# Writing the last tree's slot rows in two halves, the y half ahead of the Taylor output

## The chip, the cores and the metric

The kernel runs on one core of one Trainium2 chip. The metric is the device time of one execution in microseconds, as the median of several runs. One further execution was profiled; all rows below come from it.

## The reference, cut to what matters

The input x has 8 batches of 512 tokens with 128 features. With `xn` the layer norm of x, the output is

```
x + taylor_attention(xn) + ffn(xn)
ffn:  xn' = (xn - mean) / sqrt(std + 1e-5)
      q, k, v = tree_q(xn'), tree_k(xn'), tree_v(xn')
      y = xn' + softmax(q k^T / sqrt(128)) v          # per batch
      return y + tree_f(y)
```

`tree_*` is a hard-routed feed-forward layer: each token walks a binary tree of depth 8 by the signs of dot products, and the leaf that it reaches has its own two small matrices (128 to 16 to 128) and biases. Tree f uses GELU, the others ReLU. `taylor_attention` is a linear attention of 8 heads, whose keys and queries are expanded to second order; it ends in a projection that is added to x.

## The kernel before, in words

**Sorting.** The upper five levels of a tree give one of 32 groups. The tokens of a tree are sorted by group into slots in DRAM: 63 tiles of 128 slots, where each group begins on a new tile, so that a tile needs one group's weights. VectorE works out each token's slot (`slots_of`, L720 to L731), and POOL scatters token rows to DRAM by indirect DMAs of one tile (128 rows) each. Leaves are then worked on in 21 trios of three tiles (`all_leaves`).

**Tree f.** Its slot row (`slots_f`) has 257 words: y (128), x plus y plus the Taylor output (128), and the token's number. In SBUF the same row is `token_rows`: `xn_all` is overwritten by y once that is known (`keep_y`, L1149), and `x_all` gets y added (L905) and later the Taylor output (`add_to_x`, L778, which raises `t_added`). POOL scatters the 32 tiles at L538. For the last two batches (`EARLY` = 6 and up) it first waits for `t_added` of that batch, since the Taylor attention of these two runs after the softmax stage (`taylor(EARLY)` and `taylor(BATCH - 1)` on all engines).

**Loading.** SP waits for all 32 scatters, then runs a loop over trios: `load` (L377) fetches the first 128 words of 384 slots into one of two buffers `rows`, and L382 fetches the other 129 into `base_rows`. A `rows` buffer is free when TensorE has transposed the trio that was in it (`rows_tr`).

**Leaves.** TensorE (`all_leaves`, after `t_added` of all batches) runs, for trio k: transposes of the rows (`leaf_rows_t`, L1424), which ScalarE copies back (L1085, L1086); hidden (L1441 bias, L1442 weights), which VectorE masks by leaf (L829 to L838); transposes of the masked hidden values (L1454, L1457), to which ScalarE applies GELU (L1092) while VectorE spreads the leaf bits (L858); result (L1474, L1475). Work of different trios is woven together on TensorE: the transposes of trio k+1 stand between the tiles of hidden k, tile by tile, and those of hidden values between the tiles of result. At the start trios 0 and 1 are transposed, then hidden 0 runs, then hidden 1 with the transposes of trio 2 between its tiles. On VectorE the order is mask 0, mask 1, then for each k: L858 of k, mask k+2, and the sum of k (`add_base`, L849), which adds the base rows to the result.

**Output.** POOL waits for each sum and scatters its three tiles to their tokens (L545). Sum k waits for the output DMAs of trio k-2, because there are two result buffers. On each engine the order of instructions is written out by hand, with semaphores between engines; nothing is reordered.

Of the kernel before, what the change touches and what calls it, by code (L numbers as in the profile page):

```python
# [16 lines left out]
FP32 = mybir.dt.float32  # L17
BF16 = mybir.dt.bfloat16
I32 = mybir.dt.int32
ACT = mybir.ActivationFunctionType  # L20
ALU = mybir.AluOpType
AXIS = mybir.AxisListType

P = 128
D = 128
BATCH, SEQ = 8, 512
TOKENS = BATCH * SEQ
TILES = TOKENS // P
TPB = SEQ // P
# [12 lines left out]
SLOTS = SLOT_TILES * P  # L42
ZERO_COLS = 672
PIECES_F, ZERO_PARTS_F = 6, 112
TRIO = 3
TRIOS = SLOT_TILES // TRIO
# [6 lines left out]
QKV = 3  # L53
# [10 lines left out]

EARLY = BATCH - 2
SPANS = 2
assert all((h * FEAT) // P == h and ((h + 1) * FEAT - 1) // P == h + 1 for h in range(PACK))


def build(nc, x, w1, w2, bias, wroot, nbroot, turns, wqkv, gamma, wout, out):  # L70
    def sb(name, shape, dt=FP32):
        return nc.alloc_sbuf_tensor(name, shape, dt)
# [5 lines left out]
    slots = [nc.dram_tensor(f"slots_{r}", (SLOTS, D), FP32, kind="Internal").ap() for r in range(QKV)]  # L78
    sorted_out = [nc.dram_tensor(f"sorted_out_{r}", (SLOTS, D), FP32, kind="Internal").ap() for r in range(QKV)]

    slots_f = nc.dram_tensor("slots_f", (SLOTS, 2 * D + 1), FP32, kind="Internal").ap()
    bias_parts = nc.dram_tensor("bias_parts", (PARTS, TREES * BIAS_LEN), BF16, kind="Internal").ap()


    token_rows = sb("token_rows", [P, TILES, 2 * D + 1])
    xn_all = token_rows[:, :, 0:D]
    x_all = token_rows[:, :, D:2 * D]
    token_id = token_rows[:, :, 2 * D:2 * D + 1].bitcast(I32)
    unused_row = sb("unused_row", [P, 2 * D + 1])
    eye = sb("eye", [P, P])  # L90
    eye_bf = sb("eye_bf", [P, P], BF16)
    before = sb("before", [P, P], BF16)
# [32 lines left out]
    dest_f = sb("dest_f", [P, TILES, 1], I32)  # L125
# [111 lines left out]
    def bank(n, cols=512, banks=1):  # L237
# [11 lines left out]
        "t_qtr", "t_featT", "t_state_acc", "t_state", "t_stateT_tr", "t_stateT", "t_out", "t_attnT", "t_back", "t_attn",  # L249
        "t_attn_tr", "t_attn_T", "t_proj", "t_added",  # L250
        "q_in", "a_tr", "a_qT", "a_kT", "a_score", "a_max", "a_exp", "a_expT_tr", "a_expT_dve", "a_expT_act", "a_pv", "a_y",
        "a_ykeep", "a_ytr", "a_yT",
        "a_logit", "a_bits", "a_z", "zeroed_f", "zeros_made", "unused_ready", "turns_ready", "ones_again")}
    two = {n: [sem(f"{n}_{b}") for b in range(2)] for n in (
        "x_in", "r_tr", "r_xT", "r_logit", "r_bits", "rank", "picked", "rank_f", "picked_f",
# [7 lines left out]
    def turn_of(r, it, k):  # L263

        return (r * TRIOS + k) % 2, (r * TRIOS + k) // 2 + it
# [74 lines left out]
    with nc.Block() as block:  # L340


        @block.sync
        def _(sp):
            for half in range(2):
                mine = slice(half * TILES // 2, (half + 1) * TILES // 2)
                sp.dma_start(x_all[:, mine, :], x.rearrange("(t p) d -> p t d", p=P)[:, mine, :]).then_inc(two["x_in"][half], 16)
            sp.dma_start(wroot_sb[:, :], wroot).then_inc(s["root_in"], 16)
            sp.dma_start(threshold[:, :], nbroot.broadcast_to([P, TREES * GROUPS])).then_inc(s["root_in"], 16)
            sp.dma_start(limit[:, :], nbroot.rearrange("o n -> n o")[0:NODES, :]).then_inc(s["root_in"], 16)  # L350
            sp.dma_start(turns_raw[:, :], turns).then_inc(s["root_in"], 16)
            sp.dma_start(wqkv_raw[:, :], wqkv).then_inc(s["attn_w_in"], 16)
            sp.dma_start(gamma_sb[:, :], gamma).then_inc(s["attn_w_in"], 16)
            sp.dma_start(wout_sb[:, :], wout).then_inc(s["attn_w_in"], 16)


            sp.wait_ge(two["x_in"][1], 16)
            sp.wait_ge(s["zeros_made"], 1)
            for r in range(QKV):
                clear_slots(sp, r)  # L360
            w1_v, w2_v, _, _ = weights(0)
            sp.wait_ge(s["dest_ready"], BATCH)
            sp.dma_start(w1_v, w1[0], max_dma_last_dim=8192).then_inc(w_in[0], 16)
            sp.wait_ge(s["t_q"], EARLY)
            sp.dma_start(w2_v, w2[0], max_dma_last_dim=8192).then_inc(w_in[0], 16)

            def load_rows(r):

                src, base = (slots[r], None) if r < QKV else (slots_f[:, 0:D], slots_f[:, D:2 * D + 1])
                src = src.rearrange("(n t p) d -> n p t d", p=P, t=TRIO)  # L370
                sp.wait_ge(scattered[r], 16 * TILES)

                def load(it, k):
                    b, turn = turn_of(r, it, k)
                    sp.wait_ge(two["rows_tr"][b], turn)
                    n = it * 2 + k
                    sp.dma_start(rows[b][:, :, :], src[n] if isinstance(n, int) else  # L377
                                 src[bass.ds(n, 1), :, :, :].rearrange("a p t d -> p (a t) d")).then_inc(two["rows_in"][b], 16)
                    if r == QKV:
                        sp.wait_ge(two["base_in"][b], (it + k // 2) * 16)  # L380
                        src_b = base.rearrange("(n t p) d -> n p t d", p=P, t=TRIO)
                        sp.dma_start(base_rows[:, bass.ds(n * TRIO, TRIO), :], src_b[n] if isinstance(n, int) else  # L382
                                     src_b[bass.ds(n, 1), :, :, :].rearrange("a p t d -> p (a t) d")).then_inc(
                                         two["base_in"][b], 16)

                with sp.Fori(0, TRIOS // 2) as it:
                    load(it, 0)
                    load(it, 1)
                load(0, TRIOS - 1)

            for r in range(QKV):
                load_rows(r)

            sp.wait_ge(s["q_in"], 16 * TILES)
            with sp.Fori(0, BATCH // 2) as it:
                for b in range(2):
                    sp.wait_ge(s["a_tr"], it * 2)
                    sp.dma_start(stage[b][:, :, :], q_all[:, bass.ds((it * 2 + b) * TPB, TPB), :]).then_inc(
                        two["q_staged"][b], 16)


            sp.wait_ge(s["a_logit"], BATCH)
            sp.wait_ge(s["a_z"], BATCH)
            sp.wait_ge(s["a_ykeep"], BATCH)
            w1_v, w2_v, _, _ = weights(QKV)
            sp.dma_start(w1_v, w1[QKV], max_dma_last_dim=8192).then_inc(w_in[QKV], 16)
            sp.dma_start(w2_v, w2[QKV], max_dma_last_dim=8192).then_inc(w_in[QKV], 16)
            load_biases(sp, QKV)
            load_rows(QKV)


        @block.gpsimd
        def _(pool):
            count = {"base": 0, "per": 0, "turn": None, "n": 0}
            step = link(pool, s["pool_step"], count)
            step(nc.gpsimd.memset(unused_row[:, :], 0.0))
            nc.gpsimd.iota(unused_row[:, 2 * D:2 * D + 1].bitcast(I32), pattern=[[0, 1]], base=TOKENS,
                           channel_multiplier=0).then_inc(s["unused_ready"], 1)
            nc.gpsimd.iota(token_id, pattern=[[P, TILES], [0, 1]], base=0, channel_multiplier=1).then_inc(s["consts"], 1)
            nc.gpsimd.memset(ones_bf[:, :], 1.0).then_inc(s["consts"], 1)  # L420
            step(nc.gpsimd.memset(eye[:, :], 0.0))
# [111 lines left out]
            for t in range(TILES):  # L533
                if t % TPB == 0:
                    pool.wait_ge(s["dest_ready_f"], t // TPB + 1)
                if t // TPB >= EARLY and t % TPB == 0:
                    pool.wait_ge(s["t_added"], t // TPB + 1)
                pool.indirect_dma_start(slots_f, bass.IndirectOffsetOnAxis(ap=dest_f[:, t, :], axis=0),  # L538
                                        token_rows[:, t, :], None).then_inc(scattered[QKV], 16)

            for n in range(TRIOS):
                b, _ = turn_of(QKV, 0, n)
# [6 lines left out]
                b, _ = turn_of(QKV, 0, n)  # L549
                pool.wait_ge(two["out_done"][b], 16 * TRIO * ((TRIOS + 1 - n) // 2))  # L550

        CONSTS = 9


        @block.vector
        def _(dve):
# [223 lines left out]
            def taylor(i, first=False, last=False):  # L780
                keep_state(i)
                if not first:
                    over_weights(i - 1)
                if i is EARLY:
                    for b in range(2):
                        slots_of(step, 1, onehot_f, dest_f, "_f", 1, b)
                if not last:
                    key_products(dve, V, i + 1)
                if i is EARLY:
                    for b in range(2):  # L790
                        slots_of(step, 1, onehot_f, dest_f, "_f", 2, b)
                    for b in range(2):
                        slots_of(step, 1, onehot_f, dest_f, "_f", 3, b)
                add_constant(i, 0)
                if 1 <= i <= BATCH // 2:
                    pick(2 * i - 2)
                    pick(2 * i - 1)
                if not first:
                    add_to_x(i - 1)
                if not last:  # L800
                    query_products(dve, V, i + 1)
                add_constant(i, 1)
# [155 lines left out]
        def _(act):  # L958
# [106 lines left out]
            def clear_unused(piece):  # L1065

                act.dma_start(slots_f.rearrange("(a p k) d -> a p k d", a=PIECES_F, p=ZERO_PARTS_F)[bass.ds(piece, 1)].rearrange(
                    "a p k d -> p (a k) d"), unused_row[0:ZERO_PARTS_F, :].unsqueeze(1).broadcast_to(
                        [ZERO_PARTS_F, SLOTS // PIECES_F // ZERO_PARTS_F, 2 * D + 1])).then_inc(s["zeroed_f"], 16)

            act.wait_ge(s["unused_ready"], 1)
            for piece in range(EARLY - 2, PIECES_F):
# [601 lines left out]
```

## Time and profile before

| | |
|---|---|
| median of three runs | 657.14 us (656.81 to 661.45) |
| profiled execution | 654.88 us |
| its span, first to last instruction | 652.9 us |
| TensorE matmuls busy, share of span | 540.4 us, 83% |
| VectorE | 402.7 us, 62% |
| POOL | 361.6 us, 55% |
| ScalarE | 272.1 us, 42% |

Starts are microseconds from the span's start. The f tree takes the last part: its slots are scattered from 488 to 544 us, its leaves run from 547 to 637 and its output is scattered from 559 to 642. In the profile PE is TensorE's matmuls, PEld its weight loads, DVE VectorE, ACT ScalarE, POOL GpSimd, and SPq the issue of DMAs by SP. "L538" is line 538 of the kernel. The time in brackets behind a row is how long the engine stood idle before it, with what ended that.

### The profile page before, as it was taken

Reading aid. Unit: us, or ns where it says so; the run is one execution under the profiler, and the core shown is the slowest. Engines: PE = TensorE matmul, PEld = TensorE weight load, DVE = VectorE, ACT = ScalarE, POOL = GpSimd, SP = SyncE. Lnnn points to the kernel's source line nnn. Section 1 sums busy time; section 2 is a strip of 40 time slices with the busy share of each in tenths; the row PEclk is TensorE's granted clock in tenths of the full one; section 3 lists DMA queues with packets and bytes.
Section 4 is the critical chain, followed back from the end, with each engine's and each line's share of the span. In section 5 each row is a group of like instructions: output and inputs, shape, how many; then the busy total and the mean of one; then the engine's idle time right before and its main releaser. Section 6 shows DMA issues by size and latency. Waiting matters only on the chain.

```text
span 652.9 us, 14721 instructions
## 1 busy us (share of the span) xinstructions
PE 540.4 (83%) x4430; PEld 448.5 (69%) x4430; DVE 402.7 (62%) x1254; ACT 272.1 (42%) x684; POOL 361.6 (55%) x435
## 2 busy tenths in 40 slices
PE   0665999998888999899999989999868864888870
PEld 0344676866678999799999858788755633777760
DVE  5979299999335666466667625665785521646640
ACT  1252555664324554354455455655604321322210
POOL 8170007777788762887330057774577621567772
PEclk9896999999968999899999979999968885979975
DMA  7998045555539985998665432221064204635400
GB/s 243 401 379 193 2 86 130 138 134 190 203 105 242 275 264 155 242 283 245 166 174 142 134 89 63 76 86 37 2 267 136 96 33 134 163 100 140 131 8 0
DMA packets 98904, 99.34 MB, mean 152 GB/s; under 512 B 10101, under 2 KB 83346, under 8 KB 98048
## 3 DMA queue, kind: packets, MB, share of 16 engines
q1 hardware_dynamic: 51696, 46.96, 22.9%
q0 software_dynamic: 13648, 30.32, 15.9%
q10 hardware_dynamic: 33504, 21.27, 12.8%
q8 instruction: 39, 0.64, 0.4%
q14 instruction: 17, 0.14, 0.1%
HBM read 49.85 MB, written 48.58 MB: 151 GB/s over the span
## 4 chain that ended last, share of the span: by engine, by line
PE 65%; DVE 10%; issue 8%; DMA 7%; POOL 4%; ACT 4%; SPq 0%; POOLq 0%; DVEq 0%; ACTq 0%
PE psum L1442 9%; PE psum L1475 8%; PE psum L1328 6%; DMA rows<-slots 5%; PE psum L1527 4%; PE psum L1547 4%; PE psum L1337 4%; POOL out L545 4%; PE psum L1424 4%; DVE arena L323 4%; PE psum L1457 3%; PE psum L1311 2%; PE psum L1534 2%; PE psum L1441 2%; PE psum L1474 2%
## 5 line engine op out<-in xcount | busy, mean ns | idle before, releaser
L461 POOL DMA_INDIRECT slots<-token_rows,dest x96 | 96.4, 1004 | 79.5 <-DVE dest L740 50.1
L1442 PE MATMUL psum<-arena,leaf_place 128*128 x504 | 116.9, 317 | 0.0
L1475 PE MATMUL psum<-arena,leaf_place 128*128 x504 | 116.4, 315 | 0.1
L472 POOL DMA_INDIRECT sort_then_gather<-sorted_out,dest x64 | 60.6, 947 | 70.6 <-DMA sorted_out<-leaf_place 47.4
L1424 PE MATMUL psum<-eye,rows 128*128 128x128 f32 x252 | 70.2, 286 | 18.7 <-DMA rows<-slots_f 11.9
L1475 PEld LDWEIGHTS psum<-arena,leaf_place 128*128 128x128 f32 x504 | 80.6, 201 | 4.3 <-issue 0.2
L545 POOL DMA_INDIRECT out<-leaf_place,arena x63 | 61.6, 979 | 38.5 <-DVE leaf_place L849 21.5
L1442 PEld LDWEIGHTS psum<-arena,leaf_place 128*128 128x128 f32 x504 | 80.0, 200 | 3.5
L323 DVE TENSOR_TENSOR arena<-arena 128x480 f32<-128x480 f32 (+14 forms) x210 | 72.3, 420 | 8.0 <-ACT arena L1018 7.8
L1092 ACT ACTIVATE leaf_place<-psum 128x384 f32<-128x384 f32 x84 | 41.2, 490 | 76.8 <-PE psum L1457 76.8
L1474 PE MATMUL psum<-arena,leafT 72*128 x252 | 57.4, 228 | 18.0 <-issue 13.5
L1457 PE MATMUL psum<-eye,leaf_place 128*128 128x128 f32 x252 | 70.8, 283 | 0.0
L829 DVE TENSOR_SCALAR low<-psum 128x21 bf16<-128x21 f32 x84 | 15.6, 185 | 71.9 <-PE psum L1442 71.6
L1441 PE MATMUL psum<-arena,hot 96*128 96x136 bf16 x252 | 58.0, 230 | 0.6 <-ACT leaf_place L1086 0.5
L1328 PEld LDWEIGHTS psum<-eye,arena 128*128 128x128 f32 (+1 forms) x320 | 36.8, 145 | 29.0 <-ACT arena L1029 12.2
L1328 PE MATMUL psum<-eye,arena 128*128 128x128 f32 (+1 forms) x320 | 48.7, 290 | 9.2 <-DVE arena L323 5.0
L1424 PEld LDWEIGHTS psum<-eye,rows 128*128 128x128 f32 x252 | 36.7, 148 | 21.2 <-issue 11.8
L858 DVE TENSOR_TENSOR leafT<-psum,own_tile 72x384 bf16<-72x384 bf16 x84 | 46.4, 552 | 5.9 <-PE psum L1457 4.2
L838 DVE TENSOR_TENSOR leaf_place<-psum,leaf 128x384 f32<-128x384 f32 x84 | 46.8, 557 | 2.9
L538 POOL DMA_INDIRECT slots_f<-token_rows,dest_f x32 | 32.5, 1017 | 25.5 <-DVE token_rows L778 12.4
L1029 ACT COPY arena<-psum 128x512 f32<-128x512 f32 (+1 forms) x64 | 35.6, 591 | 22.2 <-PE psum L1328 22.2
L888 DVE TENSOR_REDUCE negmax<-psum 128x1 f32<-128x512 f32 x32 | 22.1, 691 | 32.7 <-PE psum L1527 32.7
(219 smaller groups left out, 1173.1 us busy)
## 6 DMA issues: line engine op xcount, KB each, us to landing
slots<-arena SPq DMA_DIRECT2D x3, 4032.0 KB, 24.9
rows<-slots SPq DMA_DIRECT2D x63, 192.0 KB
sorted_out<-leaf_place ACTq DMA_DIRECT2D x63, 192.0 KB
slots_f<-unused_row ACTq DMA_DIRECT2D x6, 1349.2 KB
arena<-in_w SPq DMA_DIRECT2D x2, 2176.0 KB, 8.7
arena<-in_w POOLq DMA_DIRECT2D x16, 272.0 KB, 3.6
arena<-in_w SPq DMA_DIRECT2D x2, 2048.0 KB, 14.3
arena<-in_w POOLq DMA_DIRECT2D x16, 256.0 KB, 4.1
```

Of the source, the lines that this page charges most:

```text
L323: last = engine.tensor_tensor(of[:, :, at:at + n], of[:, :, 0:n], of[:, :, apart:DH], ALU.mult)
L461: pool.indirect_dma_start(slots[r], bass.IndirectOffsetOnAxis(ap=dest[:, t, r:r + 1], axis=0), xn_all[:, t, :], None).then_inc(scattered[r ...
L472: pool.indirect_dma_start(to, None, sorted_out[r], bass.IndirectOffsetOnAxis(ap=at[:, tile, r % QKV:r % QKV + 1], axis=0)).then_inc(done, 16)
L545: pool.indirect_dma_start(out, bass.IndirectOffsetOnAxis(ap=base_rows[:, n * TRIO + t, D:D + 1].bitcast(I32), axis=0), res[b][:, t, :], No ...
L838: V.tensor_tensor(hid[b], h[:, :, 0:HID].rearrange("p t (j l) -> p t j l", l=LW), leaf[:, :, :].unsqueeze(3).broadcast_to([P, TRIO, LPG, L ...
L1328: last = T.transpose(bank(1 + n % 2)[0:chunk.stop - chunk.start, t * P:(t + 1) * P], mine, eye[:, :])
L1424: last = T.transpose(bank(b)[:, t * P:(t + 1) * P], rows[b][:, t, :], eye[:, :])
L1441: T.matmul(to, hot[b][:, t:t + 1].broadcast_to([PARTS * GROUPS, P]), b1_v, start=True, stop=False)
L1442: last = T.matmul(to, rowsT[b][:, t * P:(t + 1) * P], w1_v[:, bass.ds(g * COLS, COLS)], start=False, stop=True)
L1457: last = T.transpose(bank(4)[:, t * P:(t + 1) * P], hid[b][:, t, :, :].rearrange("p j l -> p (j l)"), eye[:, :])
L1474: T.matmul(to, leafT[b][:, t, :], b2_v[:, bass.ds(g * D, D)], start=True, stop=False)
L1475: last = T.matmul(to, hidT[b][:, t * P:(t + 1) * P], w2_v[:, bass.ds(g * D, D)], start=False, stop=True)
```

## The change

The slot row of tree f becomes two halves of 129 words (`ROW`): y and one word of padding, then x and the token's number. `half_rows` is the same DRAM tensor seen as twice as many rows of half the width. The scatters of the six early batches stay whole. Of the two late batches, the y halves are scattered right behind, as soon as the slots are known, and the x halves after `t_added`, under a semaphore of their own (`based`). VectorE works out the half rows' numbers (2 x slot, 2 x slot + 1). SP loads the rows of trios 0 and 1 once all early rows and y halves have landed, then waits for `based`, and then alternates the base of trio n with the rows of trio n + 2, in straight code instead of a loop.

```diff
-    slots_f = nc.dram_tensor("slots_f", (SLOTS, 2 * D + 1), FP32, kind="Internal").ap()
+    slots_f = nc.dram_tensor("slots_f", (SLOTS, 2 * ROW), FP32, kind="Internal").ap()
+    half_rows = slots_f.rearrange("s (h c) -> (s h) c", h=2)
...
-    token_rows = sb("token_rows", [P, TILES, 2 * D + 1])
+    token_rows = sb("token_rows", [P, TILES, 2 * ROW])
...
+    half_at = sb("half_at", [P, (BATCH - EARLY) * TPB, 2], I32)
...
+            def load_base(n):
+                b, _ = turn_of(QKV, 0, n)
+                sp.wait_ge(two["base_in"][b], n // 2 * 16)
+                src = slots_f[:, ROW:2 * ROW].rearrange("(n t p) d -> n p t d", p=P, t=TRIO)
+                sp.dma_start(base_rows[:, n * TRIO:(n + 1) * TRIO, :], src[n]).then_inc(two["base_in"][b], 16)
...
-            load_rows(QKV)
+            sp.wait_ge(scattered[QKV], 16 * TILES)
+            load(QKV, 0, 0)
+            load(QKV, 0, 1)
+            sp.wait_ge(s["based"], 16 * TPB * (BATCH - EARLY))
+            for n in range(TRIOS):
+                load_base(n)
+                if n + 2 < TRIOS:
+                    load(QKV, 0, n + 2)
...
+            nc.gpsimd.memset(token_rows[:, :, D:ROW], 0.0).then_inc(s["consts"], 1)
...
-                if t // TPB >= EARLY and t % TPB == 0:
+                if t < EARLY * TPB:
+                    pool.indirect_dma_start(slots_f, bass.IndirectOffsetOnAxis(ap=dest_f[:, t, :], axis=0),
+                                            token_rows[:, t, :], None).then_inc(scattered[QKV], 16)
+                else:
+                    if t == EARLY * TPB:
+                        pool.wait_ge(s["halves_ready"], 1)
+                    pool.indirect_dma_start(half_rows, bass.IndirectOffsetOnAxis(ap=half_at[:, t - EARLY * TPB, 0:1], axis=0),
+                                            token_rows[:, t, 0:ROW], None).then_inc(scattered[QKV], 16)
+            for t in range(EARLY * TPB, TILES):
+                if t % TPB == 0:
                     pool.wait_ge(s["t_added"], t // TPB + 1)
-                pool.indirect_dma_start(slots_f, bass.IndirectOffsetOnAxis(ap=dest_f[:, t, :], axis=0),
-                                        token_rows[:, t, :], None).then_inc(scattered[QKV], 16)
+                pool.indirect_dma_start(half_rows, bass.IndirectOffsetOnAxis(ap=half_at[:, t - EARLY * TPB, 1:2], axis=0),
+                                        token_rows[:, t, ROW:2 * ROW], None).then_inc(s["based"], 16)
...
+                    dve.wait_ge(s["dest_ready_f"], BATCH)
+                    late = dest_f[:, EARLY * TPB:TILES, :]
+                    V.tensor_scalar(half_at[:, :, 0:1], late, 2.0, 0.0, ALU.mult, ALU.add)
+                    V.tensor_scalar(half_at[:, :, 1:2], late, 2.0, 1.0, ALU.mult, ALU.add).then_inc(s["halves_ready"], 1)
```

## Rows read from the trace of the kernel before

**Rows 1.** Stretches: us, busy time (instructions) of each engine, granted clock, DMA.
```profile
520.00:537.00 17.00, 12.86 (x101) 8.32 (x100) 4.11 (x7) 4.77 (x9) 3.98 (x5) 0.93 0.11 40
...
547.30:551.40 4.10, 3.72 (x17) 3.01 (x17) 0.00 (x0) 1.13 (x4) 0.00 (x0) 0.50 0.78 206
...
576.00:586.00 10.00, 7.06 (x38) 6.29 (x36) 4.32 (x15) 1.63 (x5) 6.16 (x7) 0.66 0.31 88
```

**Rows 2.** Chain of waits, 440 to 653 us: start, length, what.
```profile
541.11 2.56 DMA slots_f<-token_rows,dest_f
...
602.53 3.03 DMA out<-leaf_place,arena
```

**Rows 3.** Timeline of POOL: start, length, line, operation, idle before and its end.
```profile
497.61 1.24 POOL L538 DMA_INDIRECT slots_f<-token_rows,dest_f  x1 [0.30 <-issue]
...
529.16 0.96 POOL L538 DMA_INDIRECT slots_f<-token_rows,dest_f  x1 [9.02 <-DVE token_rows L778]
...
537.31 0.96 POOL L538 DMA_INDIRECT slots_f<-token_rows,dest_f  x1 [3.40 <-DVE token_rows L778]
...
541.11 0.96 POOL L538 DMA_INDIRECT slots_f<-token_rows,dest_f  x1 [0.30 <-issue]
558.90 1.00 POOL L545 DMA_INDIRECT out<-leaf_place,arena  x1 [16.84 <-DVE leaf_place L849]
...
579.57 0.98 POOL L545 DMA_INDIRECT out<-leaf_place,arena  x1 [1.69 <-DVE leaf_place L849]
...
641.20 0.98 POOL L545 DMA_INDIRECT out<-leaf_place,arena  x1 [0.30 <-issue]
```

**Rows 4.** Timeline of SP's queue, the issue of DMAs.
```profile
478.45 3.95 SPq L293 DMA_DIRECT2D arena<-bias_parts  x9
...
544.42 0.41 SPq L377 DMA_DIRECT2D rows<-slots_f  x1
545.14 0.41 SPq L382 DMA_DIRECT2D arena<-slots_f  x1
```

**Rows 5.** Timeline of TensorE, 547 to 584 us.
```profile
547.36 0.88 PE L1424 MATMUL psum<-eye,rows 128*128 128x128 f32 x3 [11.55 <-DMA rows<-slots_f]
...
551.87 0.27 PE L1424 MATMUL psum<-eye,rows 128*128 128x128 f32 x1
...
552.33 0.27 PE L1424 MATMUL psum<-eye,rows 128*128 128x128 f32 x1
...
555.62 0.23 PE L1474 MATMUL psum<-arena,leafT 72*128 x1 [0.29 <-ACT leaf_place L1092]
...
582.31 0.32 PE L1441 MATMUL psum<-arena,hot 96*128 96x136 bf16 x1
...
583.19 0.32 PE L1441 MATMUL psum<-arena,hot 96*128 96x136 bf16 x1
```

**Rows 6.** Timeline of VectorE, 483 to 579 us.
```profile
483.13 0.19 DVE L701 TENSOR_SCALAR tile_i<-psum 128x32 int32<-128x32 f32 x1 [0.28 <-PE psum L1248]
...
505.13 0.75 DVE L763 TENSOR_SCALAR leaf_place<-psum,state_one 128x512 f32<-128x512 f32 x1 [2.99 <-PE psum L1337]
...
529.58 0.75 DVE L763 TENSOR_SCALAR leaf_place<-psum,state_one 128x512 f32<-128x512 f32 x1 [1.20 <-PE psum L1337]
...
535.85 0.69 DVE L778 TENSOR_TENSOR token_rows<-token_rows,psum 128x512 f32<-128x512 f32 x1 [3.03 <-PE psum L1359]
...
557.54 0.56 DVE L849 TENSOR_TENSOR leaf_place<-psum,arena 128x384 f32<-128x384 f32 x1 [0.78 <-PE psum L1475]
...
578.22 0.56 DVE L849 TENSOR_TENSOR leaf_place<-psum,arena 128x384 f32<-128x384 f32 x1 [3.41 <-DMA out<-leaf_place,arena]
```

**Rows 7.** Timeline of ScalarE, the load of the GELU table.
```profile
553.68 1.28 ACT L1092 ACT_TABLE_LOAD   x1
```

**Rows 8.** Timeline of POOL at the kernel's start.
```profile
1.29 0.26 POOL L419 IOTA token_rows<- 128x32 int32 x1
...
4.86 1.15 POOL L443 CAST leaf_place<-leaf_place 128x1160 bf16<-128x1160 f32 x1 [0.34 <-DMA leaf_place<-in_bias]
```

More of the change, by code:

```diff
@@ L66 @@
 SPANS = 2
+ROW = D + 1
 assert all((h * FEAT) // P == h and ((h + 1) * FEAT - 1) // P == h + 1 for h in range(PACK))
@@ L79, in build @@
     sorted_out = [nc.dram_tensor(f"sorted_out_{r}", (SLOTS, D), FP32, kind="Internal").ap() for r in range(QKV)]
-    slots_f = nc.dram_tensor("slots_f", (SLOTS, 2 * D + 1), FP32, kind="Internal").ap()
+    slots_f = nc.dram_tensor("slots_f", (SLOTS, 2 * ROW), FP32, kind="Internal").ap()
+    half_rows = slots_f.rearrange("s (h c) -> (s h) c", h=2)
     bias_parts = nc.dram_tensor("bias_parts", (PARTS, TREES * BIAS_LEN), BF16, kind="Internal").ap()
-    token_rows = sb("token_rows", [P, TILES, 2 * D + 1])
+    token_rows = sb("token_rows", [P, TILES, 2 * ROW])
     xn_all = token_rows[:, :, 0:D]
-    x_all = token_rows[:, :, D:2 * D]
-    token_id = token_rows[:, :, 2 * D:2 * D + 1].bitcast(I32)
-    unused_row = sb("unused_row", [P, 2 * D + 1])
+    x_all = token_rows[:, :, ROW:ROW + D]
+    token_id = token_rows[:, :, ROW + D:2 * ROW].bitcast(I32)
+    unused_row = sb("unused_row", [P, 2 * ROW])
+    half_at = sb("half_at", [P, (BATCH - EARLY) * TPB, 2], I32)
     eye = sb("eye", [P, P])
@@ L251, in build @@
         "q_in", "a_tr", "a_qT", "a_kT", "a_score", "a_max", "a_exp", "a_expT_tr", "a_expT_dve", "a_expT_act", "a_pv", "a_y",
-        "a_ykeep", "a_ytr", "a_yT",
+        "a_ykeep", "based", "halves_ready", "a_ytr", "a_yT",
         "a_logit", "a_bits", "a_z", "zeroed_f", "zeros_made", "unused_ready", "turns_ready", "ones_again")}
@@ L365, in _, with load @@
             sp.dma_start(w2_v, w2[0], max_dma_last_dim=8192).then_inc(w_in[0], 16)
+            def load(r, it, k):
+                b, turn = turn_of(r, it, k)
+                sp.wait_ge(two["rows_tr"][b], turn)
+                n = it * 2 + k
+                src = (slots[r] if r < QKV else slots_f[:, 0:D]).rearrange("(n t p) d -> n p t d", p=P, t=TRIO)
+                sp.dma_start(rows[b][:, :, :], src[n] if isinstance(n, int) else
+                             src[bass.ds(n, 1), :, :, :].rearrange("a p t d -> p (a t) d")).then_inc(two["rows_in"][b], 16)
@@ L367, in load_rows @@
             def load_rows(r):
-                src, base = (slots[r], None) if r < QKV else (slots_f[:, 0:D], slots_f[:, D:2 * D + 1])
-                src = src.rearrange("(n t p) d -> n p t d", p=P, t=TRIO)
                 sp.wait_ge(scattered[r], 16 * TILES)
[L373 to L384, printed above, removed]
@@ L386, in load_rows @@
-                with sp.Fori(0, TRIOS // 2) as it:
-                    load(it, 0)
-                    load(it, 1)
-                load(0, TRIOS - 1)
+                with sp.Fori(0, TRIOS // 2) as it:
+                    load(r, it, 0)
+                    load(r, it, 1)
+                load(r, 0, TRIOS - 1)
+            def load_base(n):
[3 more added lines that the diff above has]
+                sp.dma_start(base_rows[:, n * TRIO:(n + 1) * TRIO, :], src[n]).then_inc(two["base_in"][b], 16)
@@ L416, in _ @@
             step(nc.gpsimd.memset(unused_row[:, :], 0.0))
-            nc.gpsimd.iota(unused_row[:, 2 * D:2 * D + 1].bitcast(I32), pattern=[[0, 1]], base=TOKENS,
+            nc.gpsimd.iota(unused_row[:, ROW + D:2 * ROW].bitcast(I32), pattern=[[0, 1]], base=TOKENS,
                            channel_multiplier=0).then_inc(s["unused_ready"], 1)
+            nc.gpsimd.memset(token_rows[:, :, D:ROW], 0.0).then_inc(s["consts"], 1)
             nc.gpsimd.iota(token_id, pattern=[[P, TILES], [0, 1]], base=0, channel_multiplier=1).then_inc(s["consts"], 1)
@@ L550, in _ @@
                 pool.wait_ge(two["out_done"][b], 16 * TRIO * ((TRIOS + 1 - n) // 2))
-        CONSTS = 9
+        CONSTS = 10
         @block.vector
@@ L1068, in clear_unused @@
                     "a p k d -> p (a k) d"), unused_row[0:ZERO_PARTS_F, :].unsqueeze(1).broadcast_to(
-                        [ZERO_PARTS_F, SLOTS // PIECES_F // ZERO_PARTS_F, 2 * D + 1])).then_inc(s["zeroed_f"], 16)
+                        [ZERO_PARTS_F, SLOTS // PIECES_F // ZERO_PARTS_F, 2 * ROW])).then_inc(s["zeroed_f"], 16)
             act.wait_ge(s["unused_ready"], 1)
```

## The prediction

> **What bounds the kernel now.** I read the busy table in stretches first, for where the engines stand still. In 520 to 537 us TensorE is busy, from 547.3 its granted clock is 0.50 (1.2 of 2.4 GHz) for 4.1 us, and from 576 to 586 it is 0.66 in the mean [rows 1]. Then the chain of waits, for what ended each gap: a scatter of POOL into the f slots that lands 2.56 us after its start, before the f tree begins, and later the output scatters [rows 2]. Then POOL's own timeline [rows 3], the queue of SP [rows 4] and the three engines of the first trio [rows 5 to 7].
>
> Two things set the end. First, a fill: the residual of the last batch is added at 535.85 [rows 6], POOL scatters its four tiles from 537.31 to 541.11 [rows 3], the last lands at 541.11 + 2.56 = 543.67 [rows 2], SP issues the first rows at 544.42 [rows 4], TensorE starts on them at 547.36 [rows 5], the first sum is made at 557.54 [rows 6], and POOL's first output scatter starts at 558.90 [rows 3]. Second, POOL's 63 output scatters: 558.90 to 641.20 is 62 pitches in 82.3 us, 1.327 each, where undisturbed ones follow each other at 1.28 (0.98 busy and 0.30 of issue). The excess is 2.7 us; the largest piece is a gap of 1.69 at 579.57 [rows 3], behind a sum that waited 3.41 us for an output DMA [rows 6]. Before its first one POOL stood idle for 16.84 us, waiting for that first sum [rows 3]. So the last 83 us are POOL's, and what moves the end is when POOL's first output scatter can start, plus the gaps behind it. From its last one (641.20 + 0.98) to the span's end 10.7 us go by, which the change does not touch.
>
> **The change, part by part.**
>
> POOL's queue. Today it issues 24 early tiles, waits, 4 tiles, waits, 4 tiles. After: 24 early tiles, 8 half rows of y, a wait, 4 halves with x and the id, a wait, 4 more: 8 more scatters. The 24th ends at 529.16 - 9.02 = 520.14 [rows 3]. At a pitch of (541.11 - 537.31) / 3 = 1.267, the 8 y halves start from 520.44 to 529.3, and the 4 x halves of batch 6 end at 535.6 (their residual has been added by then: today's first full row of that batch starts at 529.16). The 4 of batch 7 wait for the add that ends at 536.54 and start at 537.31 as now. So the 8 extra scatters, 10.1 us of POOL, lie in its two idle stretches of 9.02 and 3.40 [rows 3], with 1.7 us to spare; if a half row cost the slowest pitch of this stage (1.24 + 0.30, at 497.61), 1.6 to 2.7 us of it would come out. I take nothing.
>
> The two new VectorE instructions (twice the destination, and one more) and POOL's wait for them: each is narrower than the 0.19 us conversion at 483.13, so some 0.5 us with their waits. They follow the last ranks at 502.1; VectorE then idles 2.99 us until 505.13 [rows 6], and POOL comes to its wait at 520.4. Nothing; without that cover, 0.5 us on TensorE's sums. The memset on POOL at the start: up to 0.26 us as the iota of 32 columns, and POOL idles 0.34 before the bias conversion [rows 8]. Nothing. Rows of 1032 instead of 1028 bytes: 0.4% more to scatter and clear, nothing.
>
> SP's queue. The first two loads of rows no longer wait for the Taylor output but for the y halves: 529.3 + 2.56 = 531.9, on TensorE's side by 536. TensorE has finished the projection at 535.8 and still waits for the last add; from about 537 it transposes two trios and does hidden 0 and one tile of hidden 1. That is today's stretch from 547.36 to 551.87 [rows 5], 4.5 us, over by 541.5. It then stops: the transposes of trio 2 are woven into hidden 1, and the load of trio 2 stands on SP behind the new wait for all eight x halves and behind the first base. That wait ends at 543.67 as today, or slightly sooner if half as many bytes land faster. Queued behind it are the bases and every trio from 2 on; waiting for those are TensorE inside hidden 1, with it ScalarE's third copy and the Gelu, VectorE's second mask, and so the first sum. So **the 10 us head start of TensorE is not the gain**; the gain is what it has done ahead.
>
> Load of trio 2: issue today comes 0.75 us after the landing, with a loop entry in it, and the next DMA 0.72 later [rows 4]. Straight code issues one per 3.95 / 9 = 0.44 us [rows 4], and its wake-up without a loop isn't shown: between 0.1 (nothing but the wait) and 0.75. So base 0 at 543.8 to 544.4, rows 2 at 544.2 to 545.1; I take 544.6. Landing to transposes: 547.36 - 544.42 = 2.9 [rows 4, 5], hence 547.5, against 551.87 today: 4.4 us earlier (3.8 to 4.8).
>
> A sentence of the Trainium skill bears on that landing. The chain shows 2.56 us for 128 rows of 1028 bytes and 3.03 for the 512-byte rows of the output [rows 2], so by rows narrowness buys nothing. "DMA: Bandwidth & Descriptors" (Anatomy of one DMA) fits a POOL-issued DMA as 2.0 us plus bytes over 436 GB/s, estimated 0.15 us less for half rows; the sum would be 653.8 by the one and 654.0 by the other.
>
> From there to the first sum, today 557.54 - 551.87 = 5.67 us at full clock. After, TensorE comes from 6 us of rest, and today it ran at 0.50 for 4.1 us after a rest, and at 0.66 in the mean of 576 to 586 [rows 1]. At half clock a tile of hidden takes 583.19 - 582.31 = 0.88, at full clock 552.33 - 551.87 = 0.46 [rows 5]. In those 5.67 us lie two tiles of hidden 1, three of hidden 2 and three of the result. ScalarE's table load of 1.28 [rows 7] and the Gelu run beside hidden 2, and today result 0 waits for them until 555.62 [rows 5]. Slow for some 4 us: two tiles at +0.42, with the short transposes +1.0. Slow through hidden 2 as well: +1.8 (its 1.3, part of it under the Gelu). Slow through the result too: +3.0. Not slow at all: 0. So the first sum is 4.4, 3.4, 2.6 or 1.4 us earlier; I take 3.1, between the two in the middle, since 4 to 6 us of half clock are what the rows show. The first base is then there: issued by 544.4, landed by 547.4, wanted after 553. Base n is issued one trio later than now against rows n; it is used three trios later.
>
> POOL's first output scatter thus starts at 558.90 - 3.1 = 555.8. A later trio is six tiles of 0.46 for TensorE, 2.8 us at full clock, and three pitches for POOL, 3.85, so POOL keeps its pitch and the end moves by as much. **Sum:** the profiled execution took 654.88 (span 652.9 and 2.0 around it), after 651.8. The median of the runs shown is 657.14, 2.3 above it; on that the forecast is 657.1 - 3.1 = **654.0**.
>
> **The rivals.**
>
> *Slower: late completions in the output stage.* Place: VectorE's add, which waits for the output DMA of two trios before and blocks the next mask behind it. For: it happened once (3.41 us at 578.22), TensorE rested, came back at half clock, and POOL lost 2.7 us in all. A changed order of base loads can bring more. Against: VectorE's other such waits left POOL without a gap, and the number of loads is the same. Each further episode costs 2.7; from the second on, the result is slower than before: 654.0 + 5.4 = 659.4. Chance 0.13; four of them, for 664.8, 0.05 of that.
>
> *The whole head start counts.* If trio 2 were not held back, the first sum would come 10 us earlier, with the base just landed: 647.1. For: TensorE is free and the slots hold y. Against: the written order of SP. Chance 0.06.
>
> *A clean restart.* TensorE at full clock at 547.5 (-4.4), and no gap in POOL's output (-2.7): 657.1 - 7.1 = 650.0. For: the one gap depends on one late DMA. Against: both rests seen here, before 547.3 and inside 576 to 586, were followed by half clock [rows 1]. Chance 0.13, with the partly clean cases.
>
> *Half rows are stretched by VectorE.* POOL's scatters beside VectorE's products took 1.13 to 1.24 instead of 0.96 (one of them at 497.61) [rows 3]. From 520 to 537 VectorE is busy for 4.11 us [rows 1]; if POOL stood still for all of it, the 12 scatters would end at 539.7 and the last four start 2.4 late: 656.4. It decides from a pitch of (537.31 - 520.44) / 12 = 1.41 on. Against: the scatter of 529.16 took its 0.96 beside VectorE's add at 529.58 [rows 3, 6], which reads PSUM, as do the others that the y halves will meet. Chance 0.05. The Trainium skill's "SBUF — State Buffer" (two separate sides) says that GpSimd and VectorE hold a shared port pair in turn, for whole instructions, when VectorE has two SBUF inputs or a two-port mode; the slow scatters beside the products agree.
>
> *It does not do what it says.* TensorE gets nothing done early, because the y halves wait, or rows 0 and 1 land late: 656.5 to 657. The queues speak against it. Chance 0.08.
>
> **How the numbers follow.** The forecast has 0.55, with 652.0 to 656.0 as its own range (gains of 4.4 to 1.4, rounded outwards for SP's wake-up). The range of 649.5 to 659.5 takes in the clean restart, the stretched rows, the change without effect and two late completions; it leaves out the whole head start (0.06), more than two episodes (0.05) and tails of the rest, some 2 in 10 with the spread of the runs before (656.81 to 661.45). A measurement of this kernel can tell about 1% from no change, 6.6 us. Faster by that (below 650.6): 0.06 of the head start, 0.09 of the clean restart, 0.03 of the forecast's tail, 0.18. Slower (above 663.7): 0.05 and 0.02 of tails, 0.07. The rest 0.75.
>
> **What would show it.** Right: L1424 of the first two trios near 537, a rest of TensorE of about 6 us that ends on rows of trio 2 near 547.5, half clock for some 4 us behind it, POOL's first output scatter near 555.8, and then the same 1.28 pitch. Wrong: the four x halves of batch 7 starting after 537.4, transposes of trio 2 before 545 or after 549, the first sum before 552, or output scatters with a second gap above 1.5 us.

## The result, and the profile after

The changed kernel takes 652.31 us in the median of 14 runs (642.30 to 658.67), the kernel before in 14 runs beside it 657.10 (651.95 to 661.45): 4.8 us or 0.7% less. The ratio of the two is given as 0.9884, with an interval of 0.9841 to 0.9928. It stands below the ratio of the medians because it is formed from runs within 1.5% of each kernel's fastest, which leaves out eight of the 14 of the changed kernel, whose fastest one is far out, and none of before.

The forecast was 654.0, and 0.75 on no change beyond 1%. The time lies in the range. But by the interval of this comparison the kernel got faster, by more than was forecast, and by the ratio by more than 1%. That ratio leans on the one run of 642.30, and the repeats below put the gain lower.

The profiled execution took 649.66 us (span 647.7). Its rows, first POOL's timeline (start, length, line, what, idle before and what ended it): the first scatter into the f slots, the last y half, the first x half of the last batch, the last x half, the first output scatter, the gaps behind it, and the last.

```profile
489.34 1.02 POOL L545 DMA_INDIRECT slots_f<-token_rows,dest_f  x1 [3.91 <-DVE dest_f L747]
...
529.89 0.95 POOL L550 DMA_INDIRECT slots_f<-token_rows,half_at  x1 [0.30 <-issue]
...
536.20 0.96 POOL L555 DMA_INDIRECT slots_f<-token_rows,half_at  x1 [0.31 <-issue]
...
539.99 0.96 POOL L555 DMA_INDIRECT slots_f<-token_rows,half_at  x1 [0.30 <-issue]
554.45 1.00 POOL L562 DMA_INDIRECT out<-leaf_place,arena  x1 [13.50 <-DVE leaf_place L870]
...
566.89 0.98 POOL L562 DMA_INDIRECT out<-leaf_place,arena  x1 [1.18 <-issue]
...
575.23 0.97 POOL L562 DMA_INDIRECT out<-leaf_place,arena  x1 [0.94 <-DVE leaf_place L870]
...
579.58 0.98 POOL L562 DMA_INDIRECT out<-leaf_place,arena  x1 [0.81 <-DVE leaf_place L870]
...
636.01 0.98 POOL L562 DMA_INDIRECT out<-leaf_place,arena  x1 [0.30 <-issue]
```

From the last scatter to the first output scatter it is 554.45 - 539.99 = 14.46 us, against 17.79 in [rows 3]. I call this stretch the fill. The output is nearly the same here: 62 pitches in 81.56 us, against 82.30. A half row costs POOL what a whole one does. In this profile POOL's idle stretches are gone altogether: the x halves of the last batch follow at 536.20 behind POOL's own queue, 0.96 us after the add that they need (534.55 + 0.69 = 535.24).

SP's queue shows the two early loads, then the bases and the later rows in turn:

```profile
532.18 0.93 SPq L375 DMA_DIRECT2D rows<-slots_f  x2
542.28 0.39 SPq L389 DMA_DIRECT2D arena<-slots_f  x1
542.72 0.49 SPq L375 DMA_DIRECT2D rows<-slots_f  x1
...
544.81 0.39 SPq L389 DMA_DIRECT2D arena<-slots_f  x1
```

The timeline of all engines shows the residual add of the last batch, TensorE on the first two trios, its rest until the rows of trio 2, and the first sum. Under it stand the chain of waits through the landing of the last x half and the stretches from the restart on (granted clock is the third number from the right).

```profile
534.55 0.69 DVE L795 TENSOR_TENSOR token_rows<-token_rows,psum 128x512 f32<-128x512 f32 x1 [2.58 <-PE psum L1380]
535.86 0.92 PE L1445 MATMUL psum<-eye,rows 128*128 128x128 f32 x6 [1.35 <-DMA rows<-slots_f]
...
545.39 0.47 PE L1445 MATMUL psum<-eye,rows 128*128 128x128 f32 x1 [5.66 <-DMA rows<-slots_f]
...
553.08 0.56 DVE L870 TENSOR_TENSOR leaf_place<-psum,arena 128x384 f32<-128x384 f32 x1 [0.59 <-PE psum L1496]
```

```profile
539.99 2.28 DMA slots_f<-token_rows,half_at
...
542.72 2.63 DMA rows<-slots_f
```

```profile
545.30:551.30 6.00, 5.91 (x27) 5.26 (x28) 2.12 (x10) 2.34 (x4) 0.00 (x0) 0.50 0.57 147
551.30:554.40 3.10, 2.97 (x25) 2.65 (x24) 2.38 (x8) 1.13 (x4) 0.00 (x0) 0.95 0.48 127
```

So the shape is the forecast one: TensorE starts 4.13 us before the last scatter instead of 6.25 us after it, stops for 5.66 us inside hidden 1, comes back at half clock (0.50, 1.2 GHz) and reaches the first sum 7.69 us after the rows of trio 2.

### The profile page after: what moved, and what is told of

It is laid out like the page before. It is cut to its first block, busy times and chain, and to the rows that moved or that the text cites. A ratio compares the mean times of both kernels' runs of the same rounds, so it can differ in the third digit from the quotient of the medians.

```text
span 647.7 us, 14602 instructions
## 1 busy us (share of the span) xinstructions
PE 534.6 (83%) x4430; PEld 445.0 (69%) x4430; DVE 402.8 (62%) x1256; ACT 271.7 (42%) x684; POOL 368.5 (57%) x444
## 4 chain that ended last, share of the span: by engine, by line
PE 63%; DMA 9%; DVE 8%; POOL 8%; issue 8%; ACT 3%; SPq 0%; ACTq 0%; POOLq 0%; DVEq 0%
PE psum L1463 10%; PE psum L1496 9%; DMA rows<-slots 6%; PE psum L1349 4%; PE psum L1445 4%; PE psum L1568 4%; PE psum L1548 4%; PE psum L1478 4%; POOL slots_f L545 3%; PE psum L1358 3%; DVE arena L326 2%; PE psum L1462 2%; PE psum L1495 2%; PE psum L1555 2%; PE psum L1332 2%
## 5 line engine op out<-in xcount | busy, mean ns | idle before, releaser
L1349 PE MATMUL psum<-eye,arena 128*128 128x128 f32 (+1 forms) x320 | 48.1, 288 | 9.0 <-DVE arena L326 5.0
L1106 ACT COPY hot<-group_hot 96x3 bf16 (+1 forms) x63 | 12.3, 196 | 71.5 <-PE psum L1445 70.6
```

The costliest lines, as they stand in the source:

```text
L1349: last = T.transpose(bank(1 + n % 2)[0:chunk.stop - chunk.start, t * P:(t + 1) * P], mine, eye[:, :])
```

## The experiments

Theory 1: the gain is in the fill, as what TensorE has done ahead, less its slow restart, plus quicker code on SP. Theory 2: the head start is eaten by the restart, and the gain is SP's. Theory 3: the change also shortened the Taylor stage. The profiles suggest it: from the first f scatter to the end of the last add it is 536.54 - 488.12 = 48.4 us before and 535.24 - 489.34 = 45.9 after. The first f scatter of the kernel before:

```profile
488.12 1.02 POOL L538 DMA_INDIRECT slots_f<-token_rows,dest_f  x1 [4.07 <-DVE dest_f L730]
```

### Both kernels once more

e1_before_again is the kernel before without an edit.

> The kernel before, unchanged, for a second profile. Theory 1 (the gain lies between the last scatter into the slots and the first output scatter; the Taylor stage differs between executions by chance): ratio 1.000 within 0.005; from the last scatter's start to the first output scatter's start again 17.8 us (17 to 18.6), but from the first scatter into the f slots to the end of the last residual add anything between 45.5 and 49.5 us (48.4 in the first profile). Theory 3 (the change itself shortened the Taylor stage, 45.9 us after): the stage stays at 48 to 49 us.

e6_after_again and e10_after_third are the changed kernel without an edit.

> The changed kernel, unchanged, for a second profile and beside the kernel before on the same chip. Theory 1: last scatter to first output scatter 14 to 15 us; from the first scatter into the f slots to the last residual add 45.8 or 48.4, as chance has it; 3.5 to 4.5 us less than before in the median, ratio 0.994 within 0.004.

> The changed kernel, unchanged, a third time. Theory 1: 3 to 4 us less than before in the median, ratio 0.995; last scatter to first output scatter 14 to 15 us. Rivals: no gain at all (ratio 1.000 as in its second timing), or 5 us and more as in its first (0.992).

In the table, "stage" is from the first f scatter to the end of the last add, "last" from the first f scatter to the last one, and the fill is cut in two at TensorE's first transposes behind the last scatter (trio 0 before, trio 2 after); all from the timelines, in us.

| execution | first scatter at | stage | last | fill | of it to the transposes | ratio (interval) | median, before beside it |
|---|---|---|---|---|---|---|---|
| before | 488.12 | 48.4 | 52.99 | 17.79 | 6.25 | | |
| before again | 495.83 | 48.4 | 52.96 | 18.93 | 6.20 | 1.0052 (1.0008 to 1.0097) | 659.78, 657.48 |
| after | 489.34 | 45.9 | 50.65 | 14.46 | 5.40 | 0.9884 (0.9841 to 0.9928) | 652.31, 657.10 |
| after again | 490.72 | 48.5 | 52.52 | 14.34 | 5.48 | 0.9995 (0.9951 to 1.0039) | 653.80, 654.80 |
| after, third | 488.47 | 48.5 | 52.55 | 14.35 | 5.46 | 0.9931 (0.9898 to 0.9963) | 650.69, 655.89 |

Three readings. The fill is what repeats: 14.3 to 14.5 after, 17.8 and 18.9 before. In "after again" and "after, third" TensorE did its early work at a clock of 0.50 for 4.8 us and then rested 4.75 and 4.73 us instead of 5.66; the fill is the same.

The times spread more. The medians of the three timings of one and the same pair differ by 4.8, 1.0 and 5.2 us, and the kernel before, timed against itself, comes out 0.5% apart with an interval that leaves out 1: the interval of one comparison is too narrow here. The means of the three timings differ by 5.3, 1.6 and 4.1 us; weighted by their spread that is 3.9, with 1.5 to either side, or 0.6%. And the start of the f scatter, ahead of which no edit changes anything but one memset on POOL, lies anywhere from 484 to 498 us in the twelve profiles of all kernels: that is where single executions differ most.

Of the expectations, the fill of e6 and e10 held; their times (1.0 and 5.2 us less) lie to either side of what was expected. For e1 the fill of 18.93 lies above the expected 17 to 18.6 and its ratio just outside 1.000 within 0.005; the 45.5 to 49.5 of the stage held, but without a second value in it; e3 below has that.

### The head start undone, and SP's code alone

e2_rows_behind_based:

```diff
             sp.wait_ge(scattered[QKV], 16 * TILES)
+            sp.wait_ge(s["based"], 16 * TPB * (BATCH - EARLY))
             load(QKV, 0, 0)
             load(QKV, 0, 1)
-            sp.wait_ge(s["based"], 16 * TPB * (BATCH - EARLY))
```

> The changed kernel with the loads of trios 0 and 1 put behind the wait for the x halves, so that TensorE has no head start; half rows, order of loads and straight code stay. Theory 1: only SP's quicker wake-up and the faster landing of half rows are left, 1.0 to 1.4 us; last scatter to first output scatter 16.4 to 16.8 us; about 655.9, ratio 0.998. Theory 2 (the head start is eaten by the restart at half clock, and the gain is SP's): as the changed kernel, 14.5 us and about 652.5, ratio 0.993.

e3_straight_sp, on the kernel before:

```diff
                 sp.wait_ge(scattered[r], 16 * TILES)
...
+                if r == QKV:
+                    for n in range(TRIOS):
+                        load(0, n)
+                    return
                 with sp.Fori(0, TRIOS // 2) as it:
```

> The kernel before with SP's loop over the trios of tree f written out, nothing else. Theory 1: the wake-up shrinks from 0.75 to about 0.1 us and the next loads follow 0.44 apart; last scatter to first output scatter 16.9 to 17.2 us; about 656.3, ratio 0.999. Theory 2: most of the gain, about 653, ratio 0.994.

Of e2, from the chain of waits, the landing of the last scatter and of the first rows, and from the timelines the first transposes and the first sum:

```profile
550.16 2.30 DMA slots_f<-token_rows,half_at
...
552.94 2.51 DMA rows<-slots_f
```

```profile
555.69 1.51 PE L1445 MATMUL psum<-eye,rows 128*128 128x128 f32 x6 [10.31 <-DMA rows<-slots_f]
...
566.49 0.56 DVE L870 TENSOR_TENSOR leaf_place<-psum,arena 128x384 f32<-128x384 f32 x1 [0.78 <-PE psum L1496]
```

The f scatter of this profile starts late, at 497.61, so only the fill is read from it. The transposes come 5.53 us after the last scatter's start at 550.16, 0.7 sooner than before: 0.26 by the landing, 0.27 by SP's wake-up (0.48 here, from 552.46 to 552.94, against 0.75), 0.19 from issue to transposes. But the fill is 17.7 us again, 3.2 more than in the changed kernel, and the time is 656.01 against 657.48 (ratio 0.9989, 0.9947 to 1.0030). Theory 2 falls: most of the fill's gain is the head start. My 16.4 to 16.8 was too low by a microsecond, 0.6 of it because TensorE's stretch from transposes to sum is 10.8 here against 10.2 in [rows 5, 6].

Of e3, the queue of SP and POOL's timeline:

```profile
540.10 0.40 SPq L377 DMA_DIRECT2D rows<-slots_f  x1
540.55 0.48 SPq L382 DMA_DIRECT2D arena<-slots_f  x1
```

```profile
487.04 1.02 POOL L542 DMA_INDIRECT slots_f<-token_rows,dest_f  x1 [3.99 <-DVE dest_f L734]
...
537.42 0.96 POOL L542 DMA_INDIRECT slots_f<-token_rows,dest_f  x1 [0.30 <-issue]
555.51 1.00 POOL L549 DMA_INDIRECT out<-leaf_place,arena  x1 [17.13 <-DVE leaf_place L853]
```

The last scatter lands after 2.66 us, at 540.08, and SP issues at 540.10: the wake-up is 0.02 instead of the 0.75 of [rows 2, 4]. The transposes follow 5.54 us after the last scatter, but the stretch from there to the first sum takes 11.2 us, and the fill is 18.1, not the expected 16.9 to 17.2; between the 17.8 and 18.9 of before, it shows no gain. Six runs gave 655.75 in the median, ratio 0.9898 (0.9800 to 0.9996), too wide to say more.

The stage from the first scatter to the end of the last add (532.16 + 0.69) is 45.8 us here, without any change to POOL's or VectorE's work. Together with 48.5 in two of three profiles of the changed kernel, theory 3 falls. What goes with the stage's length is TensorE's granted clock in it (third number from the right). The stage in the profiles of before, after, e3 and e8:

```profile
488.12:536.54 48.42, 39.45 (x339) 27.61 (x337) 24.22 (x64) 17.55 (x38) 28.70 (x28) 0.89 0.31 103
```

```profile
489.34:535.24 45.90, 37.04 (x339) 26.27 (x337) 24.38 (x66) 17.54 (x38) 35.07 (x36) 0.95 0.36 118
```

```profile
487.04:532.85 45.81, 36.95 (x339) 26.22 (x337) 24.14 (x64) 17.54 (x38) 28.01 (x28) 0.96 0.31 105
```

```profile
493.25:542.67 49.42, 41.04 (x339) 28.70 (x337) 24.38 (x66) 17.67 (x38) 36.59 (x36) 0.85 0.34 111
```

It is 0.95 and 0.96 in the two short ones, 0.85 in the longest, and 0.89 in the nine others, of 48.1 to 48.5 us. The profile after had a fast clock there; why the clock differs between executions was not tried.

### TensorE kept busy while it waits

e5_busy_while_waiting and e8_busy_shorter put unread matmuls into TensorE's rest, seven and four:

```diff
+                    if r == QKV and k == 1 and t == 0:
+                        for _ in range(7):
+                            T.matmul(bank(7), eye[:, :], w1_v[:, 0:512], start=True, stop=True)
                     if rows_of:
                         leaf_rows_t(*rows_of, tiles=[t])
```

> The changed kernel, with seven matmuls of 128x512 that nobody reads placed in TensorE's 5.7 us of rest ahead of the rows of trio 2 (into a bank that result 1 overwrites later). Theory 1: the 2.0 us that the first trio takes longer than before (7.7 instead of 5.7 from the rows of trio 2 to the first sum) is half clock after the rest; with TensorE kept busy it is 5.7 to 6.2, last scatter to first output scatter 12.5 to 13 us instead of 14.5, and some 1.5 to 2 us less in all. Rival: the extra time is something else (GELU's table, the new order of loads), and it stays at 7.7 and 14.5.

> As the run with seven unread matmuls, with four: those seven ran 7.8 us and held the rows of trio 2 back by some 3. Theory 1: four take about 5.4 us, trio 2 starts 5.4 to 5.9 us after the last scatter, and the first sum follows 5.7 later; last scatter to first output scatter 12.4 to 13 us against 14.4 in the changed kernel, so 1.5 to 2 us less in the median than the changed kernel beside it. Rival: as the changed kernel.

Timelines of TensorE and VectorE, e5 (each matmul has two records):

```profile
539.28 8.01 PE L1468 MATMUL psum<-arena,eye 128*128 128x512 f32 x14
547.12 0.27 PE L1445 MATMUL psum<-eye,rows 128*128 128x128 f32 x1
...
552.79 0.56 DVE L870 TENSOR_TENSOR leaf_place<-psum,arena 128x384 f32<-128x384 f32 x1 [0.78 <-PE psum L1499]
```

and e8, with the clock behind the rest:

```profile
547.25 4.08 PE L1468 MATMUL psum<-arena,eye 128*128 128x512 f32 x8
552.10 0.33 PE L1445 MATMUL psum<-eye,rows 128*128 128x128 f32 x1 [0.77 <-DMA rows<-slots_f]
...
557.82 0.56 DVE L870 TENSOR_TENSOR leaf_place<-psum,arena 128x384 f32<-128x384 f32 x1 [0.78 <-PE psum L1499]
```

```profile
552.00:557.80 5.80, 5.13 (x42) 4.55 (x43) 3.21 (x13) 3.03 (x7) 0.00 (x0) 1.00 0.79 206
```

From the transposes of trio 2 to the first sum it is now 5.67 us and 5.72 us, at a clock of 1.00, against 7.5 to 7.7 in the changed kernel's three profiles. That is the 5.67 of before: the restart's price is half clock, and the rival of another cause falls. The seven matmuls ran past the rows' landing, so e5's fill is 15.4; e8's is 12.46 (its last scatter starts at 546.73, its first output scatter at 559.19), as expected. The expected 1.5 to 2 us of time don't show: e8 has 650.42 against 650.69 for the changed kernel beside it. e5 has 648.83 against 653.80, 5 us less with a fill a microsecond longer; the fill doesn't explain that. Both had fewer gaps between output scatters (1.1 and 0.7 us in all, against 2.0, 4.1 and 3.1 in the three profiles of the changed kernel). Whether that is the matmuls' doing was not tried.

### More trios ahead of the wait

e7_three_trios_ahead moves the rows of trio 2 ahead of the wait for the x halves, e4_four_trios_ahead those of trios 2 and 3 (e9_four_trios_again is the same kernel):

```diff
-            load(QKV, 0, 0)
-            load(QKV, 0, 1)
+            for n in range(4):
+                load(QKV, 0, n)
             sp.wait_ge(s["based"], 16 * TPB * (BATCH - EARLY))
-            for n in range(TRIOS):
-                load_base(n)
+            load_base(0)
+            load_base(1)
+            for n in range(2, TRIOS):
                 if n + 2 < TRIOS:
                     load(QKV, 0, n + 2)
+                load_base(n)
```

> The changed kernel with the rows of trio 2 alone moved ahead of the wait for the x halves. Theory 1: TensorE now stops one step later, inside hidden 2 ahead of the rows of trio 3, with two tiles of hidden 2 and result 0 still to do at half clock (4.4 us); last scatter to first output scatter 11 to 12 us, between the 14.5 with two trios ahead and the 6.9 with four; about 2.5 to 3.5 us less than the changed kernel. Rival (it is the first base that limits): 6.9 as with four.

> The changed kernel with rows of trios 2 and 3 also loaded ahead of the wait for the x halves, and bases 0 and 1 right behind that wait. Theory 1: TensorE goes on through hidden 1, hidden 2 and result 0 without the 5.7 us of rest; the first sum then waits for base 0 alone; last scatter to first output scatter 2.3 + 2.7 + 1.4 = 6.4 us instead of 14.5, so 7 to 8 us less than the changed kernel: about 645, ratio 0.981. Theory 2: a head start is worth nothing, so about 652, ratio 0.993. If late output DMAs eat it: 648 to 650 with more gaps between output scatters.

> The version with four trios ahead once more, beside the changed kernel on the same chip. Theory 1: last scatter to first output scatter 6.5 to 7.5 us; 7 to 8 us less than the changed kernel, 10 to 12 less than before, ratio 0.983. Rival: the 14 us below the kernel before that the first timing of it showed hold, ratio 0.978, and there is a gain that the fill doesn't explain.

Timelines of POOL, SP and VectorE in e4, from the last scatter to the first output scatter:

```profile
537.12 0.95 POOL L557 DMA_INDIRECT slots_f<-token_rows,half_at  x1 [0.30 <-issue]
...
539.42 0.92 SPq L389 DMA_DIRECT2D arena<-slots_f  x2
...
542.64 0.56 DVE L872 TENSOR_TENSOR leaf_place<-psum,arena 128x384 f32<-128x384 f32 x1 [1.12 <-DMA arena<-slots_f]
...
544.00 1.00 POOL L564 DMA_INDIRECT out<-leaf_place,arena  x1 [5.92 <-DVE leaf_place L872]
```

The first sum now waits for base 0 alone, 3.2 us after its issue, and the fill is 6.88. In e9 TensorE was at half clock there (0.50 for 8.5 us from its first transposes), and the fill is 8.55, above the expected 6.5 to 7.5. In e7:

```profile
546.05 0.95 POOL L555 DMA_INDIRECT slots_f<-token_rows,half_at  x1 [0.30 <-issue]
...
551.48 0.33 PE L1445 MATMUL psum<-eye,rows 128*128 128x128 f32 x1 [1.17 <-DMA rows<-slots_f]
...
555.74 1.00 POOL L562 DMA_INDIRECT out<-leaf_place,arena  x1 [8.73 <-DVE leaf_place L870]
```

The stop is one step later, as expected, at the rows of trio 3. It cost less than my 11 to 12 us: the fill is 9.69, since TensorE rested 1.17 only and went on at full clock (tiles 0.46 apart). So with two, three and four trios ahead of the wait the fill is 14.4, 9.7 and 6.9 to 8.6 us. The medians are 643.08 and 644.86 for four (ratios 0.9831, 0.9779 to 0.9883, and 0.9860, 0.9823 to 0.9897) and 645.62 for three (0.9855, 0.9809 to 0.9901). Four trios ahead beats both kernels: its medians lie 14.4 and 11.0 us below the kernel before beside them, and in e9 5.8 below the changed kernel beside it, where the fill is 5.8 shorter. The rival of e9, 14 us once more, did not hold. Three ahead came out 8.2 us below the changed kernel beside it, more than the 2.5 to 3.5 expected and more than the 4.7 of its fill; that surplus stays open, as in e5, which was timed beside the same runs.

## Why the prediction missed

**The mechanism held in outline.** POOL's extra scatters have the pitch of 1.26 and fit into its idle stretches where the Taylor stage is long (in the profile after, with the short stage, they held the last batch back by 0.7 us: 0.96 us behind the add instead of 0.27); the two VectorE instructions and the memset cost nothing that shows; SP's order stopped TensorE inside hidden 1; the rest ended in half clock; the output kept its pitch between gaps, and the end moved with the first output scatter, less what the gaps took. The whole head start did not count, as e7 and e4 show by giving it back. Stretched scatters and a change without effect did not occur.

**The terms that were mis-sized.**

- SP's wake-up and the landing. I had the rows of trio 2 at the last scatter plus 6.4 us (547.5 - 541.11); they came at 5.4 to 5.5. The wake-up is 0.01 to 0.02 where I took the middle between 0.1 and 0.75, from issue to transposes it is 2.67 to 2.75 where I took 2.9, and a half row lands in 2.27 to 2.31 us (eight profiles) against 2.56 to 2.66 for a whole one (three), where I took no difference. I chose the output's rows as the nearest and they were not. The Trainium skill's "DMA: Bandwidth & Descriptors" (Anatomy of one DMA) had the sign right, with 0.15 us as an estimate from its fit; the traces have about 0.3. The loop need not be the whole of the 0.75: e2, in straight code with one more wait written in front of the DMA, has 0.48. The Trainium skill's "Runtime: NRT & Kernel Launch" (Instruction fetch mechanics) calls runtime control flow expensive; e3 agrees in the sign, with 0.02 against 0.75 for the same wait without and with the loop.
- The restart. I took 1.3 us, between 1.0 and 1.8; it is 1.8 to 2.0 in three profiles, with 0.50 for six microseconds where [rows 1] had 4.1. This one was too cheap. "TensorE: Matmul & The Clock Gate" (HAM oscillation) of the Trainium skill says that a wait for DMA long enough puts the array back to half rate, so that each burst behind it starts slow; e5 and e8 agree, with 5.67 and 5.72 us when the wait is filled with matmuls.
- POOL's start behind the last add, which I left as it was. Before, it scatters 0.77 us after the add's end (537.31 - 536.54; 0.78 in e1 and e3). After, in the two profiles where POOL really waits, 0.27. The last scatter is thereby 0.45 us nearer to the first one. What shortens that wake-up was not tried. The kernel before has two waits written in front of this scatter and the changed one has one, and on SP one wait more went with the same half microsecond (e2's 0.48 against e3's 0.02); that makes it a candidate, no more.
- The base of comparison. The sum stood on one profile of before, whose own restart was a short one: 4.1 us at 0.50 against seven in e1,

```profile
554.90:562.00 7.10, 6.55 (x30) 5.68 (x31) 1.65 (x9) 1.24 (x5) 0.00 (x0) 0.50 0.62 170
```

where the same stretch from transposes to first sum takes 11.4 us instead of 10.2, and the fill is 18.9. By the mean of the two the fill shrinks by 4.0 us, not 3.3, and with POOL's 0.45 the first output scatter comes 4.4 us earlier; the forecast had 3.1.

**The step that failed** is the path from the last scatter to the first output scatter: the load of trio 2 was put 1.0 us too late and POOL's start behind the add at nothing, the restart 0.6 too cheap, and the measure of before was a short one; together the gain there was forecast 1.3 us too small. That the time was still near is luck, as the output then gave some of it back: its 62 pitches take 82.6 us in the mean of the three profiles after and 81.4 in the two before. The timed difference of 3.9 (2.3 to 5.4) holds the 3.1 as well as the 4.4. The other step that failed is the claim that a measurement couldn't tell less than 1% from no change, for which I took the spread of three runs: the first comparison left no change outside its interval, and the three together do. That the first put the ratio as low as 0.9884 is partly chance, as the two later timings show.

The rival of late completions got a little: gaps between output scatters came to 2.7 and 1.0 us before and 2.0, 4.1 and 3.1 after. e2, with the new order of loads, has 3.1, and e3, with the old one, 1.2. Seven profiles don't settle whether that belongs to the change.

## What to carry to other kernels

A load moved ahead of a wait is worth the work that can be finished with it, not the time by which it starts: follow the consumer to the first operand that still stands behind the wait, and put as many loads ahead as the consumer's written order needs (of those tried here four, not two). A rest in the middle of TensorE's work can be paid twice, once as the rest and once as half clock behind it: the rests of 4.7 to 5.7 us here were followed by six microseconds at 0.50, those of 1.17 in e7 and 0.77 in e8 were not. Where single executions differ by ten microseconds from chance upstream, judge an edit by the stretch it acts on, in several profiles of both kernels.

## What was not expected of the hardware

- A scatter of 128 rows costs POOL 1.26 us in pitch for rows of 516 and of 1032 bytes alike, but the half rows land about 0.3 us sooner (2.27 to 2.31 against 2.56 to 2.66).
- SP's first DMA behind a semaphore comes 0.75 us after the landing with a loop in front (before, e1), 0.01 to 0.02 in straight code (e3 and the changed kernel), and 0.48 in straight code with one more wait in front (e2).
- The same instructions from the first f scatter to the last add took 45.8 or 45.9 us in two profiles and 48.1 to 49.4 in the ten others, whichever kernel it was, with a granted clock of 0.95 to 0.96 and of 0.85 to 0.89.
- The releaser named in a row can be the wrong one of two. In the changed kernel the third sum is shown as waiting for a base, the next one for an output DMA:

```profile
560.40 0.56 DVE L870 TENSOR_TENSOR leaf_place<-psum,arena 128x384 f32<-128x384 f32 x1 [1.46 <-DMA arena<-slots_f]
564.32 0.56 DVE L870 TENSOR_TENSOR leaf_place<-psum,arena 128x384 f32<-128x384 f32 x1 [1.48 <-DMA out<-leaf_place,arena]
```

The base that the third sum needs is the third of SP's queue above, issued at 544.81. A base took about 3 us to land in e4, so this one was long there. The likelier wait is the other one, for the output DMA of the trio two before, whose last scatter started at 557.05 and by the 3.03 us of [rows 2] landed at 560.1: the third sum starts 3.35 us after that scatter, and the next sum 3.43 after its own, at 560.89.
